# 16-head attention: VectorE's small SBUF operations on ScalarE and GpSimd, and one maximum for the shift

### What does this kernel compute?

```
scale = DH ** -0.5                         # 16 heads of 64
q = _split_heads(einsum('bnd,df->bnf', layernorm(x), Wq))
k, v = split(einsum('bmc,cf->bmf', context, Wkv), 2, axis=-1)
k = concatenate((null_k, _split_heads(k)), axis=-2)   # one null key and value
v = concatenate((null_v, _split_heads(v)), axis=-2)
attn = softmax(einsum('bhid,bhjd->bhij', q * scale, k), axis=-1)
out = einsum('bhij,bhjd->bhid', attn, v)
out = einsum('bnf,fd->bnd', out.transpose(0, 2, 1, 3).reshape(b, -1, INNER), Wout)
x = x + (out - mu) * rsqrt(var + EPS) * ln_scale + ln_bias
```

### What does the change do?

The pair's null scores are copied by ScalarE as a third row beside the two rows of maxima, and one VectorE reduction over the three gives the shift. GpSimd makes `z`, the low part of the null weight, the normalised output, the eps of the variance and the normalised rows of both layer norms; ScalarE makes the negated shift and the two copies of the null weight. VectorE keeps the maxima, the reciprocals, the low parts and the statistics. The instruction that makes the next pair's first maximum now also waits for the shift, since `most` is read later.

```diff
-        most = sb("most", [P, 2, QT, 2])
-        top, z, p0 = sb("top", [P, QT, 2]), sb("z", [P, QT, 2]), sb("p0", [P, QT, 2])
+        most = sb("most", [P, 3, QT, 2])
+        z, p0 = sb("z", [P, QT, 2]), sb("p0", [P, QT, 2])
...
+            def shifts(at, j):
+                null = null_all[:, :, 2 * (j % PAIRS):2 * (j % PAIRS) + 2]
+                pool.wait_ge(shift_done, at.pair(j) + 1)
+                nc.gpsimd.tensor_tensor(z[:, :, :], null, shift[:, :, :].bitcast(F32), ALU.subtract).then_inc(z_done, 1)
+            def null_low(at, j):
+                flat = cols[:, :, :, :].rearrange("p t e d -> p (t e) d")
+                pool.wait_ge(p0_done, at.pair(j) * 2 + 2)
+                nc.gpsimd.tensor_tensor(flat[:, :, 2], p0[:, :, :].rearrange("p t e -> p (t e)"), flat[:, :, 1], ALU.subtract
+                                        ).then_inc(cols_done, 1)
+            def normalise(at, j):
+                n = at.pair(j)
+                pool.wait_ge(rden_done, n * 2 + 2)
+                pool.wait_ge(pvs_done, n + 1)
+                nc.gpsimd.tensor_tensor(oT[:, j % PAIRS, :], pvs[j % 2][:, :], den[:, :], ALU.mult).then_inc(norm_done, 1)
             def root(i, count):
+                pool.wait_ge(stats_done[i], count * (2 * QT) + 2 * QT)
+                nc.gpsimd.tensor_tensor(mv[i][:, :, 1:2], mv[i][:, :, 1:2], epsc[:, :, i:i + 1], ALU.add).then_inc(rstd_done[i], 1)
...
+            def normalise_rows(i, dst, done, b):
+                pool.wait_ge(rstd_done[i], b * 2 + 2)
+                alone(pool)
+                for t in range(QT):
+                    ins = nc.gpsimd.tensor_scalar(dst[:, t, :], dst[:, t, :], mv[i][:, t, 0:1], rstd[i][:, t, :],
+                                                  ALU.subtract, ALU.mult)
+                ins.then_inc(done, 1)
...
+                    if j >= 2 or at.before:
+                        normalise(at, j - 2)
                     if j == 2 and at.before:
                         root(1, at.b - 1)
+                        normalise_rows(1, yn, yn_done, at.b - 1)
                     add(at, j, 2)
...
                     if j == 4 and at.more:
                         root(0, at.b + 1)
+                        normalise_rows(0, xn, xn_done, at.b + 1)
                     add(at, j, 4)
+                    if j < 7 or at.more:
+                        shifts(at, j + 1)
...
                     add(at, j, 5)
+                    if j < 7 or at.more:
+                        null_low(at, j + 1)
...
+            def put_null(at, j):
+                act.wait_ge(turn_free, at.place("N+" if j == PAIRS else "N0") + 1)
+                wait(act, shift_done, at.pair(j))
+                nc.scalar.copy(most[:, 2, :, :], null_all[:, :, 2 * (j % PAIRS):2 * (j % PAIRS) + 2]).then_inc(null_put, 1)
             def null_exponent(at, j):
+                flat = cols[:, :, :, :].rearrange("p t e d -> p (t e) d")
                 act.wait_ge(z_done, at.pair(j) + 1)
                 nc.scalar.activation(p0[:, :, :], z[:, :, :], ACT.Exp, scale=SCALE).then_inc(p0_done, 1)
+                nc.scalar.mul(cols[:, :, :, 0], shift[:, :, :].bitcast(F32), -1.0)
+                act.wait_ge(p0_done, at.pair(j) * 2 + 1)
+                nc.scalar.copy(flat[:, :, 1:4:2].bitcast(F32R), p0[:, :, :].rearrange("p t e -> p (t e)").unsqueeze(2
+                               ).to_broadcast([P, 2 * QT, 2])).then_inc(p0_done, 1)
...
             def maximum(at, j, i):
                 dve.wait_ge(mx_full, at.place(f"L{j}.{i}") + 1)
+                if i == 0:
+                    wait(dve, shift_done, at.pair(j))
                 nc.vector.tensor_reduce(most[:, i // QT, i % QT, :], mx[:, :, :], AX_X, ALU.max).then_inc(mx_free, 1)
-            def shifts(at, j):
-                n, null = at.pair(j), null_all[:, :, 2 * (j % PAIRS):2 * (j % PAIRS) + 2]
+            def largest(at, j):
                 dve.wait_ge(mx_free, at.place(f"L{j}.{CHUNKS - 1}") + 1)
-                nc.vector.tensor_tensor(top[:, :, :], most[:, 0, :, :], most[:, 1, :, :], ALU.max).then_inc(shift_chain, 1)
-                dve.wait_ge(shift_chain, n * 2 + 1)
-                nc.vector.tensor_tensor(shift[:, :, :], top[:, :, :], null, ALU.max).then_inc(shift_chain, 1)
-                dve.wait_ge(shift_chain, n * 2 + 2)
-                nc.vector.tensor_tensor(z[:, :, :], null, shift[:, :, :].bitcast(F32), ALU.subtract).then_inc(z_done, 1)
-                for c in (0,):
-                    nc.vector.tensor_scalar(cols[:, :, :, c], shift[:, :, :].bitcast(F32), -1.0, None, ALU.mult)
+                dve.wait_ge(null_put, at.pair(j) + 1)
+                nc.vector.tensor_reduce(shift[:, :, :].rearrange("p t e -> p (t e)"), most[:, :, :, :].rearrange(
+                    "p n t e -> p (t e) n"), AX_X, ALU.max).then_inc(shift_done, 1)
-            def null_columns(at, j):
-                flat = cols[:, :, :, :].rearrange("p t e d -> p (t e) d")
-                p0_flat = p0[:, :, :].rearrange("p t e -> p (t e)")
-                dve.wait_ge(p0_done, at.pair(j) * 2 + 1)
-                nc.vector.tensor_copy(flat[:, :, 1:4:2].bitcast(F32R), p0_flat.unsqueeze(2).to_broadcast([P, 2 * QT, 2])
-                                      ).then_inc(p0_done, 1)
-                dve.wait_ge(p0_done, at.pair(j) * 2 + 2)
-                nc.vector.tensor_tensor(flat[:, :, 2], p0_flat, flat[:, :, 1], ALU.subtract).then_inc(cols_done, 1)
...
-            def normalise(at, j):
-                n = at.pair(j)
-                dve.wait_ge(rden_done, n * 2 + 2)
-                dve.wait_ge(pvs_done, n + 1)
-                nc.vector.tensor_tensor(oT[:, j % PAIRS, :], pvs[j % 2][:, :], den[:, :], ALU.mult).then_inc(norm_done, 1)
...
-                nc.vector.tensor_scalar(mv[i][:, :, 1:2], mv[i][:, :, 1:2], eps, None, ALU.add
-                                        ).then_inc(rstd_done[i], 1)
...
-            def normalise_y(b):
-                dve.wait_ge(rstd_done[1], b * 2 + 2)
-                for t in range(QT):
-                    ins = nc.vector.tensor_scalar(yn[:, t, :], yn[:, t, :], mv[1][:, t, 0:1], rstd[1][:, t, :],
-                                                  ALU.subtract, ALU.mult)
-                ins.then_inc(yn_done, 1)
```

More of the change, by code:

```diff
@@ L221, in cross_attention_16 @@
         mx_full, mx_free = sem("mx_full"), sem("mx_free")
-        shift_chain, z_done, p0_done, cols_done = sem("shift_chain"), sem("z_done"), sem("p0_done"), sem("cols_done")
+        null_put, shift_done, z_done, p0_done, cols_done = sem("null_put"), sem("shift_done"), sem("z_done"), sem("p0_done"), sem("cols_done")
         pvs_done, rden_done, norm_done = sem("pvs_done"), sem("rden_done"), sem("norm_done")
-        xn_done, ln_chain, rstd_done = sem("xn_done"), [sem(f"ln_chain{i}") for i in "xy"], [sem(f"rstd_done{i}") for i in "xy"]
+        xn_done, stats_done, rstd_done = sem("xn_done"), [sem(f"stats_done{i}") for i in "xy"], [sem(f"rstd_done{i}") for i in "xy"]
         r_loaded = sem("r_loaded")
@@ L390, in _ @@
             root(0, 0)
+            normalise_rows(0, xn, xn_done, 0)
             split_q(0)
@@ L398, in _ @@
                 split_k(n)
+                if n == 1:
+                    shifts(first, 0)
+                    null_low(first, 0)
             def body(at):
@@ L442, in _ @@
             all_batches(pool, body)
+            last = At(batches - 1, False, True)
+            for j in (6, 7):
+                normalise(last, j)
             root(1, batches - 1)
+            normalise_rows(1, yn, yn_done, batches - 1)
             for step in range(3):
@@ L768, in _ @@
                 store_values(first, 0, i)
+            put_null(first, 0)
             high_q(first, 1)
@@ L827, in body @@
                         exponent(at, j, 2 * d + 1)
+                        if d == 1 and (j < 7 or at.more):
+                            put_null(at, j + 1)
                         between(at, j, d)
@@ L900, in invert, with statistics @@
                 nc.vector.reciprocal(den[:, h * HALF:(h + 1) * HALF], den[:, h * HALF:(h + 1) * HALF]).then_inc(rden_done, 1)
-            def normalise(at, j):
-                n = at.pair(j)
-                dve.wait_ge(rden_done, n * 2 + 2)
-                dve.wait_ge(pvs_done, n + 1)
-                nc.vector.tensor_tensor(oT[:, j % PAIRS, :], pvs[j % 2][:, :], den[:, :], ALU.mult).then_inc(norm_done, 1)
-            def statistics(i, srcs, eps, b):
+            def statistics(i, srcs, b):
@@ L909, in statistics @@
                 for t in range(QT):
-                    nc.vector.bn_stats(stats[i][:, t, :], srcs[t]).then_inc(ln_chain[i], 1)
-                dve.wait_ge(ln_chain[i], b * (2 * QT) + QT)
+                    nc.vector.bn_stats(stats[i][:, t, :], srcs[t]).then_inc(stats_done[i], 1)
+                dve.wait_ge(stats_done[i], b * (2 * QT) + QT)
                 alone(dve)
                 for t in range(QT):
-                    nc.vector.bn_aggr(mv[i][:, t, :], stats[i][:, t, :]).then_inc(ln_chain[i], 1)
```

(36 more changed lines are left out.)

### What does the profiler show before the change?

The page is one execution under the profiler, slowest core; times in us unless marked ns, Lnnn a source line. Parts: engine busy times, 40 slices in busy tenths (PEclk is TensorE's granted clock), DMA queues, the critical chain, the costliest instruction groups (busy, mean ns, idle before and its releaser), DMA issues. The chain is left out here.

```text
span 3840.9 us, 59161 instructions
## 1 busy us (share of the span) xinstructions
PE 3371.5 (88%) x21346; PEld 2237.0 (58%) x21362; DVE 2401.4 (63%) x3209; ACT 1578.9 (41%) x2266; POOL 1750.0 (46%) x1139
## 2 busy tenths in 40 slices
PE   5999989999999999999999999983556999999788
PEld 4665655665666565566566656642334666666577
DVE  3556566566565656556656665644985878888644
ACT  1333333333333333333333333331455887888321
POOL 2655565555564556556555555651103223222232
PEclk8999999999999999999999999996997999999899
DMA  2010010010001001001000100001112111111111
GB/s 81 20 40 26 19 42 26 25 46 25 18 22 41 25 19 42 25 25 46 25 18 22 42 25 19 25 1 66 49 45 66 50 52 58 44 49 39 51 33 33
DMA packets 173526, 136.99 MB, mean 36 GB/s; under 512 B 7264, under 2 KB 163296, under 8 KB 173280
## 3 DMA queue, kind: packets, MB, share of 16 engines
q1 hardware_dynamic: 173280, 133.69, 11.1%
HBM read 116.89 MB, written 16.78 MB: 35 GB/s over the span
## 5 line engine op out<-in xcount | busy, mean ns | idle before, releaser
L350 POOL TENSOR_TENSOR a_total<-a_total,a_p 128x1024 f32<-128x1024 f32 x384 | 933.2, 2430 | 654.3 <-ACT a_p L733 642.4
L876 DVE TENSOR_REDUCE a_most<-a_mx 128x2 f32<-128x1024 f32 x512 | 625.9, 1223 | 741.6 <-PE a_mx L523 741.5
L733 ACT ACTIVATE a_p<-a_st 128x1024 f32<-128x1024 f32 x512 | 497.7, 1023 | 434.9 <-PE a_st L549 434.9
L562 PE MATMUL a_pv<-a_p,a_v 128*64 128x512 f32 x2048 | 496.1, 605 | 0.9 <-ACT a_p L733 0.9
L350 POOL TENSOR_TENSOR a_total<-a_p 128x1024 f32<-128x1024 f32 x64 | 152.9, 2389 | 396.3 <-ACT a_p L733 396.3
L1891 DVE CUSTOM_DVE_ANT_0 c_masked<-c_slot,c_penalty 128x1024 f32<-128x1024 f32 x256 | 312.7, 1222 | 32.3 <-PE c_slot L1730 27.5
L1809 ACT ACTIVATE c_probs<-c_masked,c_shift 128x1024 f32<-128x1024 f32 x256 | 295.1, 1153 | 46.9 <-DVE c_shift L1891 45.6
L454 PE MATMUL a_turn<-a_wvh,a_cTh 128*128 128x256 f32 x1024 | 308.9, 302 | 1.6 <-DVE a_kT1l L849 1.0
L455 PE MATMUL a_turn<-a_wvl,a_cTh 128*128 128x256 f32 x1024 | 295.5, 289 | 0.0
L456 PE MATMUL a_turn<-a_wvh,a_cTl 128*128 128x256 f32 x1024 | 294.9, 288 | 0.0
L1740 PE MATMUL c_tb<-c_ident,c_probs 128*128 128x128 f32 x2048 | 284.4, 282 | 7.3 <-DVE c_pt L1898 6.5
(11 more groups left out here) (261 smaller groups left out, 6786.6 us busy)
## 6 DMA issues: line engine op xcount, KB each, us to landing
a_wk_raw<-in_L_xattn_Wkv SPq DMA_DIRECT2D x64, 256.0 KB, 2.9
a_wv_raw<-in_L_xattn_Wkv SPq DMA_DIRECT2D x32, 512.0 KB, 3.8
a_ctx_in<-in_ctx SPq DMA_DIRECT2D x30, 512.0 KB, 4.9
a_wq_raw<-in_L_xattn_Wq SPq DMA_DIRECT2D x64, 128.0 KB, 2.3
c_k_in<-in_ctx SPq DMA_DIRECT2D x16, 512.0 KB, 4.4
c_v<-in_ctx SPq DMA_DIRECT2D x16, 512.0 KB, 4.0
a_xn<-in_x SPq DMA_DIRECT2D x8, 512.0 KB, 4.6
a_xo<-in_x SPq DMA_DIRECT2D x8, 512.0 KB, 3.9
```

Of the source, the lines that this page charges most:

```text
L350: nc.gpsimd.tensor_tensor(total[par][:, :, :], before, p[:, k % RING, :, :], ALU.add).then_inc(sum_done, 1)
L562: mm = nc.tensor.matmul(pv[e * DH:(e + 1) * DH, :], v[(j // 2) % 2][:, k, col:col + DH], p[:, k % RING, e, :], start=False, stop=(k == BLO ...
L733: nc.scalar.activation(p[:, k % RING, :, :], st[k % 2][:, :, :], ACT.Exp, scale=SCALE).then_inc(exp_done, 1)
L876: nc.vector.tensor_reduce(most[:, i // QT, i % QT, :], mx[:, :, :], AX_X, ALU.max).then_inc(mx_free, 1)
```

### How fast was the old version?

| | |
|---|---|
| median of the timed runs | 3837.53 us |
| profiled execution, its own time | 3842.72 us |
| its span | 3840.9 us |
| busy in the span | TensorE 88%, VectorE 63%, GpSimd 46%, ScalarE 41% |
| busy from 400 to 2400 us | TensorE 1880.27, VectorE 1201.29, GpSimd 1132.77, ScalarE 673.93 us |
| TensorE's waits for VectorE from 400 to 2400 us, all rows | 110.8 us |
| granted TensorE clock from 400 to 2400 us | 0.98 |

### Did it help?

The kernel now needs 2.7% less time.

The changed kernel takes 3732.39 us (median of 4 runs, 3726.35 to 3739.68) against 3837.06 us before (4 runs); the ratio is 0.9727, with a 95% interval of 0.9695 to 0.9758. That is 104.7 us less (93 to 117 by the interval), where 3742 us, about 96 us less, had been forecast.

The account below looks back on a forecast made before the run. The prediction took TensorE as the limit while the changed layer runs, with waits for VectorE held up by GpSimd. It summed 3837.5 - 91 (waits) - 20 (hidden matmul ends) + 15 (GpSimd's cost) = 3742 us, range 3700 to 3788.

Parts of the forecast that it names:

- Waits that go: In the changed layer, 400 to 2400 us: of TensorE's 111 us waiting for VectorE, 73 us go.
- The step from 2000 us to the whole layer: Scaling the removed TensorE waits: 73 us in 2000 us become 91 us in the layer's 2,500.
- The one reduction runs undisturbed: On VectorE, the one small reduction replacing two maxima was expected to run undisturbed, as reductions from PSUM do.
- What the change costs: GpSimd's added work: 15 us charged for the serial opening and closing and the third pair of a batch.
- The 20 us for hidden ends of matmuls: At TensorE's waits: modelled ends of matmuls hide some of each wait, so 20 us more gain, as an estimate.
- The other side: ScalarE and TensorE wait for in-order GpSimd's z and last null column: 2.5 us per pair, about 3885 us; slower given 0.04.

Follow-up runs that it names:

- GpSimd quiet: Kernel before, VectorE's program untouched, GpSimd's additions and output steps cut to 8 columns, its weight splits kept; 3740.86 us against 3833.28 us, ratio 0.9746.

### Why was the prediction right?

The main cause is shown: VectorE's small operations on SBUF stood still while GpSimd worked, and TensorE waited for the low parts and maxima queued behind them. With VectorE's instructions left as before and GpSimd's additions and output steps cut to 8 columns, the kernel took 3740.86 us, 92 us less than the kernel before beside it, while a subtraction of 8 elements went from 729 to 167 ns and a cast of 16 elements from 1576 to 173 ns. The full change gave 104.7 us. About two thirds of that is idle time of TensorE; the rest is time in which it worked slowly, mostly behind those waits, at a granted clock of 0.50.

The Trainium skill, "SBUF — State Buffer", sections "SBUF: two separate sides" and "Who interferes with whom", states that a VectorE instruction with two SBUF inputs contends with a GpSimd instruction that reads SBUF, and that whichever comes second blocks for the whole of the other; that `tensor_reduce` never contends on trn2. The traces agree: 2.29 us for a subtraction of 8 elements beside a 2.36 us addition that began just before it, and 179 to 186 ns for all 64 of the reductions over the three rows of maxima, with GpSimd at work two thirds of the time. Two SBUF inputs were not needed for a hold-up here: the cast of 16 elements has one, and was held too (1576 against 173 ns).

Step by step:

- **Waits that go.** The forecast took 111 us of TensorE's waits for VectorE in 2000 us and let 38 stay: 25 because a second look at the next pair's scores must wait for the first's maximum even with an idle VectorE, and 13 for the PSUM tile `turn`. Measured: 38.3 us stay, of them 31.8 for maxima (23.0 + 8.8) and 6.5 for `turn` (5.0 + 1.5). The mechanism was right; that the sum fits to the microsecond is luck, as one part was 7 us too small and the other as much too large. The step from 2000 us to the whole layer was right as well: 91 us forecast, 88 measured (the waits for VectorE up to the last output without the one for the last normalisation, 167.9 and 80.0 us).
- **The one reduction runs undisturbed.** Right, at 181 ns in the mean.
- **What the change costs.** Forecast 15 us: opening and closing, and the third pair of a batch. Measured: in the third pair TensorE waits 1.8 us for the last null column, which GpSimd makes behind an addition, 12.5 us over the eight batches; at the end, four rows take GpSimd 4.83 us instead of VectorE's 1.38, and the last normalisation 1.26 instead of 0.69, 4 us. Together 16.5 us. At the opening nothing shows: the first look starts at 57.32 us after the change and at 58.51 before.
- **The 20 us for hidden ends of matmuls.** This was a guess for the part of each wait that modelled ends of matmuls hide. The reason was wrong and the term half of what was measured. Matmuls were slow, not only hidden: with many of the waits the granted clock fell to 0.50, and TensorE worked on at the lower of its two levels. With the same matmuls its busy time fell by 36.3 us in six batches and by 38.8 in the layer. One minus the granted clock, added up over windows of 1 us, is 44 us in those six batches before and next to nothing after. In the layer the sum so comes to 88 + 39 - 17 = 110 us, what the two profiled executions differ by, where the forecast had 91 + 20 - 15 = 96; the medians differ by 104.7. So this one term makes the miss, against 2 to 3 us each by which the waits and the cost were forecast too well.
- **The other side** (each pair loses 2.5 us because GpSimd makes small operations in order between its additions) showed itself in one pair of eight, with 1.8 us.

What the operations were worth had little to do with their own time. The pair's normalisation took VectorE the longest of all that was moved, 83 us in 2000 us; put back alone it costs the kernel 1.5 us, no more than noise, and brings no wait for VectorE back. The shift chain (the small operations from the maxima to the shift and the null columns) costs 53.6 us put back alone, and the row normalisations of the layer norms 19.2. Chain and rows together cost 118 us: in the third pair the rows delay the maxima and the chain follows late, so the next look waits 3.1 us where either alone leaves 1.6. In the profiled executions the layer is 39.6 us longer with both back than the parts alone add up to; of these 28.1 are idle time of TensorE and 11.5 busy time, with the same matmuls. So its waits make most of this surplus and the slower matmuls the smaller part.

Open: what makes the clock drop. Of the 25 drops in the six batches before, 22 come during a wait of 1.5 to 4.8 us or less than 3 us behind it. Three (at 680, 1321 and 1960 us) come with TensorE busy in all of the 8 us before, just behind the narrow matmuls of the null scores; the changed kernel shows one such at 351 us. A wait of 2.54 us at 1203 us is followed by none, and neither are waits of 1.3 to 2.0 us in the six batches after the change (one of 1.8 us just ahead of them, at 500 us, is). Why the drops became so rare, while the narrow matmuls stayed, wasn't tried; with GpSimd quiet 10 of 24 were left in 2000 us, with 57 of the 111 us of waits.

### What carries over to other kernels?

When an operation of 8 elements takes 2 us in a profile, look at which other engine's operation ends in the same moment: it is not work but a hold-up, and what counts is what stands behind it in the queue. Move those operations first that stand ahead of something the limiting engine waits for; one with slack behind it was worth nothing here, however long it looked, and hold-ups that met in one queue cost more than their sum. Where a wait on TensorE is some microseconds long, price also the time after it, in which the granted clock may be low: here that was more than a third of the gain within the batches.

### What did the runs show that was not expected?

GpSimd takes 1225 ns for a row normalisation of 128x256 with two scalars per partition, three times as long as its 128x256 operation with two constants (407 ns) and as VectorE's 410 ns with GpSimd quiet. A single reduction takes the place of two maxima without a hold-up, so the form of the instruction mattered here, not only its engine. The clock fell with waits as short as 1.5 us, though not with every wait, and all but one of the 25 drops in six batches cost the same, 1.6 to 1.7 us by one minus the granted clock.
